# Node loads in seven pieces, one-hots of the early groups in two buffers, and three tiles made in every group of pass 1

## The chip, the cores and the metric

The kernel runs on one core of a Trainium2 chip. Five engines work side by side and meet at semaphores: TensorE (PE; PEld is its weight load), VectorE (DVE), ScalarE (ACT), GpSimd (POOL) and SyncE (SP). SP, ACT and POOL also issue DMAs. The metric is the device time of one execution in microseconds. The kernel before took 1596.27 us in the median of three runs (1592.5, 1596.27 and 1725.1).

## The reference, cut to what matters

Two graph layers over 6250 nodes of 96 features and 100,000 edges, sorted by destination:

```python
# layer 0, one message per edge, gated
edge_input = concat([x[src], edge_attr])                  # 96 + 32
messages = gelu(edge_input @ mW1 + mb1) @ mW2 + mb2
gates = sigmoid(gelu(edge_input @ gW1 + gb1) @ gW2 + gb2)
aggregated = segment_sum(messages * gates, dst)
update = gelu(concat([x, aggregated]) @ uW1 + ub1) @ uW2 + ub2
x = layernorm(x + layernorm(x + update) * ln_g + ln_b)
# layer 1, GCN with self loops
norm = dinv[row] * edge_weight * dinv[col]
out = segment_sum((x @ W)[row] * norm, col) + b
x = layernorm(x + out)
```

## The kernel before, in words

**Groups.** The edges are cut into 98 groups of 1024 (eight tiles of 128). Nodes are cut into 49 blocks of 128.

**Pass 1** walks the groups (function `step1` on each engine). GpSimd gathers the 1024 source rows of a group by eight indirect DMAs (L499) into one of eight slots; it may run eight groups ahead, up to the transposes that free a slot. TensorE transposes a group's rows (L596), multiplies them by the message and gate weights (L621, L624), and sums the gated messages by destination with a one-hot matmul into a window of 80 nodes (L569). ScalarE copies the transposes (L895) and does gelu (L912); VectorE gates the messages, and adds the window to the sums. Beside every second group a block of 128 nodes is updated (`agg`, `upd_in`, `upd_out`, and VectorE's `block1`). These updates read the node rows twice: `x_t` (97 rows of 6272, the features with a row of ones) and `x_nat` (128 partitions, 49 blocks of 96). SP loads both whole, at its start (L433, L434), as the last of the start's loads.

**Pass 2** sums neighbours. A group is handled in one of two ways. 56 of the 98 groups are *gathered*: eight indirect DMAs from the table of pass 1's results and eight one-hot matmuls (L817). The other 42 are *dense*: the edge weights of a group's tile are laid into a matrix of source cell by place, and the group's sum is then 49 matmuls with `x_nat`, without a gather. Such a matrix is made by VectorE's one-hots (`hots`, L1290 and L1294), two matmuls a tile on TensorE, and a copy by ScalarE. For 30 dense groups ("P", *stored*) this happens in pass 1: TensorE's `tile_cells` (L651), ScalarE's `tile_copy` (L953) into one of three buffers `ready_b`, and SP's store of 275 KB to `b_table` (L456); pass 2 loads them in halves (L442), and two of them go through one set of 49 matmuls (L728). The other 12 ("B", *made*) are made in pass 2 itself (L700, L958, sums L722). Pass 2 goes in 28 turns, given by the string `SHAPES`; `TAKES` says how many gathered groups each turn takes in.

**The order of pass 1's tiles.** Groups 2 to 97 make 2 and 3 tiles in turn (`MADE`). In a group TensorE makes the first tile at its start, with three tiles the second between the two halves of the hidden matmuls, and the last at its end. Each ScalarE copy first waits until the store that used the same buffer, three tiles earlier, has landed (`s_stored`). SP issues all of it in one order: it waits for a tile's copy, issues the store, and in every second group writes one finished block to `x1s_early`.

**The early groups.** Four gathered groups are read before all blocks are finished: their rows from the first 39 blocks are gathered, and the rest is added by a small dense part (`early_hots`, `early_cells`, `early_sums`) behind the first two made turns. The four share one buffer of one-hots, so VectorE makes those of one group when TensorE has read the ones before.

Of the kernel before, what the change touches and what calls it, by code (L numbers as in the profile page):

```python
# [5 lines left out]
P = 128  # L6
# [23 lines left out]
TW = TG * WD  # L30
ROW = 14
STARTS = (0, 3, 5, 8, 10, 12)
MIXED = NG // ROW * ROW
# [3 lines left out]
DENSE = [SITES[i] for i in SITE]  # L37
SHAPES = 'P B PP B PP B PP PP B PP B PP B PP B PP PP B PP B PP B PP PP B PP B P'.split()
KIND = [kind for shape in SHAPES for kind in shape]
# [18 lines left out]
BATCHES = NG - CELL_AT  # L58
MADE = (2, 3)
FIRST = [sum(MADE[m % 2] for m in range(n)) for n in range(BATCHES + 1)]  # L60
READY = 3
CELLS = 2 * HW
# [32 lines left out]
TURNS2, PLACE, PARTS = second_pass()  # L95
assert FIRST[BATCHES] == len(STORED) * TG and FIRST[BATCHES] % READY == 0 and not set(EARLY) & set(SITES)
assert all(a + b <= HOTS for a, b in zip(TAKES, TAKES[1:]))
# [5 lines left out]
def gnn_kernel(nc, t, out):  # L103
# [11 lines left out]
    with ctx:  # L115
# [10 lines left out]
        ones_b = sb("ones_b", [P, P], bf16)  # L126
        shared = sb("shared", [P, TG * (CELLS + P)])
        iota_i = shared[:, 2560:2560 + HW].bitcast(i32)
# [54 lines left out]
        hot_low = shared[:, TG * CELLS:TG * (CELLS + P)].rearrange("p (k c) -> p k c", k=TG)  # L183
        RING = sum(MADE)
        ring_place = shared[:, 0:RING * CELLS].rearrange("p (k c) -> p k c", k=2 * RING)
        ring_low = shared[:, RING * CELLS:RING * (CELLS + P)].rearrange("p (k c) -> p k c", k=RING)
        early_place = shared[:, 0:TG * LATE_C].rearrange("p (k c) -> p k c", k=TG)
        early_b = [shared[:, TG * LATE_C + LATE_B * TW * i:TG * LATE_C + LATE_B * TW * (i + 1)] for i in range(2)]
        assert TG * LATE_C + 2 * LATE_B * TW <= TG * CELLS
        early_part_of = {e: part for part, q in enumerate(EARLY_IN) for e in EARLY_IN[q]}  # L190
# [62 lines left out]
        s_wts = sem("s_wts")  # L253
        s_nodes = sem("s_nodes")
        s_const = sem("s_const")
# [165 lines left out]
        def _(sp):  # L421
# [29 lines left out]
            def end1():  # L451
                for n in range(BATCHES):
                    for i in range(FIRST[n], FIRST[n + 1]):
                        p, k = i // TG, i % TG
                        sp.wait_ge(s_tile_out, i + 1)
                        sp.dma_start(b_table[P * p:P * (p + 1), :].rearrange("p (h k x) -> p h k x", h=2, k=TG)[:, :, k, :],  # L456
                                     ready_b[i % READY].rearrange("p (h x) -> p h x", h=2)).then_inc(s_stored[i % READY], 16)
                    b = n // 2 - LAG - 5
                    if n % 2 == 0 and 0 <= b < DONE_B:
                        sp.wait_ge(s_xs, b + 1)  # L460
                        sp.dma_start(x1s_early[P * b:P * (b + 1), :], x_nat[:, b, :]).then_inc(s_early, 16)
                for i in range(READY):
                    sp.wait_ge(s_stored[i], 16 * (FIRST[BATCHES] // READY))
# [20 lines left out]
            with sp.If(hard < 1):  # L484
                end1()

        @block.gpsimd
# [68 lines left out]
        def _(pe):  # L556
# [89 lines left out]
            def tile_cells(i, pair, n, g):  # L646
                if i == FIRST[n]:
                    pe.wait_ge(s_tile_hot, n + 1)
                    pe.wait_ge(s_feat, g + 1)
                for m in range(2):  # L650
                    mm = nc.tensor.matmul(ps_pair[pair][:, m, 0:HW], ring_low[:, i % RING, :], ring_place[:, 2 * (i % RING) + m, :],  # L651
                                          start=True, stop=True)
                mm.then_inc(s_tile_cells, 1)
# [5 lines left out]
            def agg(b, n, added, copied):  # L659

                pe.wait_ge(s_acc, added)
                if isinstance(b, int) and b == 0:
                    pe.wait_ge(s_wts, WTS_LANDED)
                    pe.wait_ge(s_nodes, 32)
                    pe.wait_ge(s_fill, 1)

                wait(pe, s_xstc, copied)
                nc.tensor.matmul(ps_bt[0:ND, 0:P * n], mw2[:, :], acc1[0:ND + 1, ds(P * b, P * n)],
                                 start=True, stop=True).then_inc(s_agg, n)
# [151 lines left out]
            def early_cells(e):  # L821
                wait(pe, s_early_out, e - 1)
                for k in range(TG):
                    if k % (TG // 2) == 0:
                        pe.wait_ge(s_early_hot, 2 * e + 2 * k // TG + 1)
                    c = LATE_C * (k % (TG // 2))
                    mm = nc.tensor.matmul(ps_pair[e % 2][:, k // (TG // 2), c:c + LATE_C], hot_low[:, k, :], early_place[:, k, :],
                                          start=True, stop=True)
                    if k % (TG // 2) == TG // 2 - 1:
                        mm.then_inc(s_early_cells, 1)  # L830
# [235 lines left out]
        def _(dve):  # L1066
# [230 lines left out]
            def early_hots(e, m):  # L1297
                ks = range(TG // 2 * m, TG // 2 * (m + 1))
                first = [es[0] for es in EARLY_IN.values()]
                if e in first:  # L1300
                    dve.wait_ge(s_cells, TG * first.index(e) + TG // 2 * (m + 1))
                else:
                    dve.wait_ge(s_early_cells, 2 * (e - 1) + m + 1)
                t0 = DT0 + TG * e
                for k in ks:
                    nc.vector.tensor_scalar(hot_low[:, k, :], places_ps[:, 0:P], src_low[:, t0 + k:t0 + k + 1],
                                            weight[:, TG * EARLY[e] + k:TG * EARLY[e] + k + 1], ALU.is_equal, ALU.mult)
                shape = [P, TG // 2, LATE_C]
                nc.vector.tensor_tensor(early_place[:, ks[0]:ks[-1] + 1, :], cell[:, t0 + ks[0]:t0 + ks[-1] + 1, 1:2].to_broadcast(shape),
                                        places_ps[:, 0:LATE_C].rearrange("p (o w) -> p o w", o=1).to_broadcast(shape),  # L1310
                                        ALU.is_equal).then_inc(s_early_hot, 1)
# [6 lines left out]
            def tile_hots(n):  # L1318
# [3 lines left out]
                for p in range(tiles[0] // TG, tiles[-1] // TG + 1):  # L1322
                    ks = [i % TG for i in tiles if i // TG == p]
                    r = (TG * p + ks[0]) % RING
                    last = hots(STORED[p], ks, ring_low[:, r:r + len(ks), :], ring_place[:, 2 * r:2 * (r + len(ks)), :])
                last.then_inc(s_tile_hot, 1)

            def dense2(q, m):
                ks = range(TG // 2 * m, TG // 2 * (m + 1))
                i = BUILT.index(q)  # L1330
                if i == 0 and m == 0:
                    for r in range(READY):
                        dve.wait_ge(s_stored[r], 16 * (FIRST[BATCHES] // READY))
                wait(dve, s_cells, TG * (i - 1) + ks[-1] + 1)
# [23 lines left out]
            def block1_sums(firsts, seconds, easy):  # L1358
# [5 lines left out]
                if n_a:  # L1364
                    these = ds(firsts[0], n_a)
                    if isinstance(firsts[0], int) and firsts[0] == 0:
                        dve.wait_ge(s_nodes, 32)
                    dve.wait_ge(s_upd, firsts[-1] + 1)
# [234 lines left out]
```

## Time and profile before

| | |
|---|---|
| median of three runs | 1596.27 us |
| the profiled execution | 1594.25 us, span 1592.5 us |
| TensorE busy | 1410.7 us, 89% of the span |
| GpSimd busy | 1163.7 us, 73% |
| VectorE busy | 1104.0 us, 69% |
| ScalarE busy | 562.0 us, 35% |
| mean DMA rate | 141 GB/s, 224.13 MB |
| chain that ended last | PE 71%, SP's queue 8%, POOL 8%, issue 6% |

Busy shares are means over stages with different limits. GpSimd's instructions are gathers of 0.94 us with 0.30 us between two of them in which it waits for nothing that the profile shows, so it can be at its pace while the page calls it 73% busy. SP's instructions are issues of DMAs; a long one means that the queue could not take it. Matmul records overlap, so the time that a step takes is read from the chain of waits, where each piece is counted once, rather than from the mean of one record. Times below are in microseconds from the start of the span.

### The profile page before, as it was taken

The page shows a single profiled execution, that of the slowest core. Times are in us where ns is not written, and L with a number is a line of the kernel's source. Part 1 is how long each engine was busy: PE and PEld are TensorE (multiplying, and loading weights), DVE is VectorE, ACT ScalarE, POOL GpSimd, SP SyncE. Part 2 cuts the span into 40 slices and gives each one's busy share as a digit, 9 for nine tenths or more (in the row PEclk, how much of TensorE's full clock was granted, in tenths as well). Part 3 has the DMA queues.
Part 4 walks back from the last instruction along what each step waited for, and adds up shares of the span by engine and source line. Part 5 has one row for each costly group of instructions (what it writes and reads, how often), then busy time and mean ns, then how long its engine had stood idle before and what let it go on. Part 6 is the DMA issues. An engine that isn't in the chain of part 4 may idle for free.

```text
span 1592.5 us, 29282 instructions
## 1 busy us (share of the span) xinstructions
PE 1410.7 (89%) x10198; PEld 1277.4 (80%) x10199; DVE 1104.0 (69%) x2930; ACT 562.0 (35%) x988; POOL 1163.7 (73%) x1241
## 2 busy tenths in 40 slices
PE   3415999999999999999999888889999999999996
PEld 2315888888888888888888777778999999899996
DVE  6313888888888888888888787865564554446554
ACT  1103555555555555555555444311101121111110
POOL 7775777777777777777777777765777777777773
PEclk9667999999999999999999999899999999999998
DMA  3423554554554555555555444544465455546631
GB/s 107 124 65 107 137 129 130 147 137 130 141 135 130 142 143 131 145 132 132 145 137 131 129 129 128 149 151 144 157 217 159 158 176 192 165 157 202 227 104 30
DMA packets 141911, 224.13 MB, mean 141 GB/s; under 512 B 47709, under 2 KB 110717, under 8 KB 133983
## 3 DMA queue, kind: packets, MB, share of 16 engines
q1 hardware_dynamic: 91376, 146.96, 26.4%
q0 software_dynamic: 39296, 60.44, 19.4%
q10 hardware_dynamic: 11088, 14.80, 3.3%
q8 instruction: 84, 1.38, 0.4%
q14 instruction: 67, 0.55, 0.1%
HBM read 147.72 MB, written 74.37 MB: 139 GB/s over the span
## 4 chain that ended last, share of the span: by engine, by line
PE 71%; SPq 8%; POOL 8%; issue 6%; ACT 3%; DVE 3%; DVEq 1%; DMA 1%; ACTq 0%
PE ps_hid L624 15%; PE ps_win L569 9%; PE ps_xt L651 8%; POOL rows L499 8%; PE ps_hid L651 6%; SPq L437 6%; PE ps_xt L596 5%; PE ps_xt L728 5%; PE ps_hid L728 5%; PE ps_bt L722 4%; PE ps_hid L621 4%; PE ps_win L817 3%; PE ps_xt L700 2%; PE ps_hid L700 2%; SPq L434 2%
## 5 line engine op out<-in xcount | busy, mean ns | idle before, releaser
L499 POOL DMA_INDIRECT rows<-in_x_nat,idx x782 | 740.6, 947 | 251.4 <-issue 236.5
L499 POOL DMA_INDIRECT rows<-x1s_table,idx x414 | 390.7, 944 | 143.6 <-issue 123.7
L624 PE MATMUL ps_hid<-mats,large 128*128 128x192 f32 x1568 | 322.7, 329 | 0.0
L624 PEld LDWEIGHTS ps_hid<-mats,large 128*128 128x128 f32 x1568 | 269.9, 192 | 13.8 <-issue 1.0
L912 ACT ACTIVATE large<-ps_hid 128x768 f32<-128x768 f32 x196 | 159.1, 811 | 222.5 <-PE ps_hid L624 218.8
L1294 DVE TENSOR_TENSOR shared<-cell,ps_fix 128x1100 f32<-128x1100 f32 (+3 forms) x138 | 212.5, 1540 | 0.0
L596 PE MATMUL ps_xt<-ident,rows 128*96 128x128 f32 x784 | 106.2, 280 | 80.7 <-ACT shared L953 48.8
L651 PE MATMUL ps_xt<-shared 128*128 128x275 f32 x576 | 159.3, 399 | 4.2 <-DVE shared L1294 4.2
L596 PEld LDWEIGHTS ps_xt<-ident,rows 128*96 128x96 f32 x784 | 91.3, 130 | 87.8 <-ACT shared L953 49.1
L569 PEld LDWEIGHTS ps_win<-hot,large 128*98 128x98 f32 x1568 | 146.7, 168 | 16.3 <-issue 13.8
L569 PE MATMUL ps_win<-hot,large 128*98 128x80 f32 x1568 | 154.4, 252 | 4.1 <-DVE acc L1208 2.4
L1510 DVE TENSOR_TENSOR acc<-acc,ps_win 96x80 f32 x98 | 22.9, 234 | 169.5 <-PE ps_win L808 146.6
L621 PE MATMUL ps_hid<-b_split,ones_b 128*128 128x384 bf16 x392 | 129.1, 329 | 5.9 <-DVE step L1149 4.9
L651 PEld LDWEIGHTS ps_xt<-shared 128*128 128x128 f32 x576 | 108.9, 192 | 25.4 <-DVE shared L1294 4.5
L953 ACT ACTIVATE shared<-ps_xt 128x550 f32<-128x550 f32 x144 | 90.7, 630 | 95.5 <-DMA b_table<-shared 50.0
L895 ACT ACTIVATE large<-ps_xt 96x1024 f32<-96x1024 f32 x98 | 100.0, 1020 | 64.0 <-PE ps_xt L596 58.7
L1256 DVE TENSOR_SCALAR ps_fix<-squash 128x8 f32<-128x8 f32 x98 | 16.6, 170 | 149.6 <-ACT squash L933 149.3
L1290 DVE TENSOR_SCALAR shared<-ps_fix,src_low,weight 128x128 f32<-128x128 f32 x336 | 118.7, 402 | 0.3 <-issue 0.3
L728 PE MATMUL ps_hid<-large,x_nat 128*96 128x176 f32 (+1 forms) x784 | 118.0, 307 | 0.0
L728 PE MATMUL ps_xt<-large,x_nat 128*96 128x176 f32 (+1 forms) x784 | 117.7, 307 | 0.0
L953 ACT ACTIVATE shared<-ps_hid 128x550 f32<-128x550 f32 x96 | 60.4, 630 | 156.9 <-PE ps_hid L651 156.9
L728 PEld LDWEIGHTS ps_hid<-large,x_nat 128*96 128x96 f32 x784 | 112.9, 162 | 0.0
(189 smaller groups left out, 2186.0 us busy)
## 6 DMA issues: line engine op xcount, KB each, us to landing
b_table<-shared SPq DMA_DIRECT2D x240, 275.0 KB
large<-b_table SPq DMA_DIRECT2D x60, 1100.0 KB, 5.5
rows<-in_x_nat,idx POOLq DMA_INDIRECT x782
large<-in_edge_t ACTq DMA_DIRECT2D x96, 128.0 KB
rows<-x1s_table,idx POOLq DMA_INDIRECT x414
large<-in_x_t SPq DMA_DIRECT2D x1, 2376.5 KB
out_nodes<-y SPq DMA_DIRECT2D x49, 48.0 KB
x1s_table<-x_nat ACTq DMA_DIRECT2D x45, 48.0 KB
```

The source lines that it names most:

```text
L499: nc.gpsimd.indirect_dma_start(out=rows[slot][:, k, :], out_offset=None, in_=table, in_offset=bass.IndirectOffsetOnAxis(ap=idx[:, TG * g + ...
L569: mm = nc.tensor.matmul(ps_win[0:rws, 0:W], lhs[:, k, :], hot[u][:, k, :], start=(k == 0), stop=(k == TG - 1))
L596: mm = nc.tensor.transpose(ps_xt[m // 4][0:ND, P * (m % 4):P * (m % 4 + 1)], rows[v][:, m, :], ident[:, :])
L621: nc.tensor.matmul(ps_hid[j][:, 0:2 * HC], ones_b[:, :], flat(b1_split[:, :, :]), start=True, stop=False)
L624: mm = nc.tensor.matmul(ps_hid[j][:, HC * q:HC * (q + 1)], feat[u][:, P * m:P * (m + 1)], w1[:, :], start=False, stop=(q == 1))
L651: mm = nc.tensor.matmul(ps_pair[pair][:, m, 0:HW], ring_low[:, i % RING, :], ring_place[:, 2 * (i % RING) + m, :], start=True, stop=True)
L728: mm = nc.tensor.matmul(raw_sums(q), x_nat[:, c, :], stored_cells(q, c), start=(c == 0), stop=(c == NB - 1))
L895: nc.scalar.activation(feat[u][0:ND, :].rearrange("p (m c) -> p m c", m=2), ps_pair[0][0:ND, :, :], ACT.Copy).then_inc(s_feat, 1)
L912: nc.scalar.activation(flat(hid[u][:, 4 * half:4 * half + 4, :]).rearrange("p (j c) -> p j c", j=2), ps_pair[1][:, :, 0:2 * HC], ACT.Gelu) ...
L953: nc.scalar.activation(ready_b[i % READY].rearrange("p (m x) -> p m x", m=2), ps_pair[pair][:, :, 0:HW], ACT.Copy).then_inc(s_tile_out, 1)
L1290: nc.vector.tensor_scalar(low[:, i, :], places_ps[:, 0:P], src_low[:, t0 + k:t0 + k + 1], weight[:, TG * g + k:TG * g + k + 1], ALU.is_equ ...
L1294: return nc.vector.tensor_tensor(place, cells.to_broadcast(shape), places_ps.rearrange("p (o w) -> p o w", o=1).to_broadcast(shape), ALU.i ...
```

## The change

Three things change. (1) The two node loads leave SP's start. They are cut into seven pieces of seven blocks each, with a semaphore for each, and SP issues piece `c` at the start of batch `CHUNK_AT[c]` = 1, 12, 26, 40, 54, 68, 82 (batch n is group n + 2), ahead of that batch's stores; TensorE and VectorE wait for the piece that a block lies in. (2) Every group of pass 1 from the third on makes three tiles: 288 instead of 240, so 36 groups are stored, 8 are made in pass 2, and 54 instead of 56 are gathered. `SHAPES` has 27 turns, 17 of them of two stored groups instead of 14. (3) The early groups get two buffers each for their two kinds of one-hots, and `early_hots` waits only for the made turn's cells.

```diff
-ROW = 14
-STARTS = (0, 3, 5, 8, 10, 12)
+ROW = 24
+STARTS = (0, 3, 5, 8, 10, 12, 14, 16, 18, 20, 22)
...
-SHAPES = 'P B PP B PP B PP PP B PP B PP B PP B PP PP B PP B PP B PP PP B PP B P'.split()
+SHAPES = 'P B PP PP B PP PP B PP PP PP B PP PP B PP PP B PP PP PP B PP PP B PP P'.split()
...
-MADE = (2, 3)
+MADE = (3, 3)
...
-TAKES = (0, 0, 3, 2, 3, 3, 2, 3, 2, 1, 3, 3, 2, 0, 3, 2, 3, 1, 0, 3, 2, 3, 2, 1, 0, 3, 3, 3)
+TAKES = (0, 0, 2, 3, 3, 1, 3, 2, 2, 1, 3, 0, 3, 1, 3, 1, 3, 2, 3, 3, 2, 2, 2, 1, 3, 3, 2)
...
+CHUNK = 7
+CHUNKS = NB // CHUNK
+CHUNK_AT = [max(1, 2 * CHUNK * c - 2) for c in range(CHUNKS)]
...
+        def nodes_landed(eng, b, n, every):
+            if isinstance(b, int):
+                for c in range(CHUNKS):
+                    if (every and b == 0) or (not every and CHUNK * c in range(b, b + n)):
+                        eng.wait_ge(s_nodes[c], 32)
...
-            sp.dma_start(x_t[:, :], t["x_t"]).then_inc(s_nodes, 16)
-            sp.dma_start(x_nat[:, :, :], t["x_nat"].rearrange("(b p) c -> p b c", p=P)).then_inc(s_nodes, 16)
+            def nodes(c):
+                b = slice(CHUNK * c, CHUNK * (c + 1))
+                sp.dma_start(x_t[:, P * CHUNK * c:P * CHUNK * (c + 1)], t["x_t"][:, P * CHUNK * c:P * CHUNK * (c + 1)]).then_inc(s_nodes[c], 16)
+                sp.dma_start(x_nat[:, b, :], t["x_nat"].rearrange("(b p) c -> p b c", p=P)[:, b, :]).then_inc(s_nodes[c], 16)
...
             def end1():
                 for n in range(BATCHES):
+                    for c in range(CHUNKS):
+                        if CHUNK_AT[c] == n:
+                            nodes(c)
                     for i in range(FIRST[n], FIRST[n + 1]):
...
             def early_hots(e, m):
                 ks = range(TG // 2 * m, TG // 2 * (m + 1))
-                first = [es[0] for es in EARLY_IN.values()]
-                if e in first:
-                    dve.wait_ge(s_cells, TG * first.index(e) + TG // 2 * (m + 1))
-                else:
-                    dve.wait_ge(s_early_cells, 2 * (e - 1) + m + 1)
+                dve.wait_ge(s_cells, TG * (early_part_of[e] + 1))
```

SP's queue around the end of the start; `in_x_t` and `in_x_nat` are the node rows in HBM, `b_table` the stored matrices. Before:

```order
L432 DMA large<-in_edge_t 32x1024
L433 DMA large<-in_x_t 97x6272
L434 DMA x_nat<-in_x_nat 128x49x96
L437 DMA x1s_early<-y 128x96
L483 TENSOR_LOAD steer
L483 ISA x2
L484 COMPARE_AND_BRANCH
L456 DMA b_table<-shared 256x1x275 x37
```

And now:

```order
L446 DMA large<-in_edge_t 32x1024
L454 DMA x1s_early<-y 128x96
L503 TENSOR_LOAD steer
L503 ISA x2
L504 COMPARE_AND_BRANCH
L476 DMA b_table<-shared 256x1x275 x3
L450 DMA large<-in_x_t 97x896
L451 DMA x_nat<-in_x_nat 128x7x96
L476 DMA b_table<-shared 256x1x275 x33
```

The two loads stood ahead of the first store; now the first three stores are ahead of the first piece, and the stores of the next group stand right behind it. The other six pieces lie in the same way between the stores of two groups.

TensorE in an even group of pass 1, from its hidden matmuls (`ps_hid`) on; L651, now L675, is a tile, L596, now L619, the transposes of the next group. Before:

```order
L621 MATMUL ps_hid<-b1_split,ones_b 128x384
L624 MATMUL ps_hid<-mats,large 128x192 x2
L596 MATMUL ps_xt<-ident,rows5 96x128 x8
L762 MATMUL ps_bt<-ident,x_nat 96x128
L569 MATMUL ps_win<-hot0,large 98x80 x8
```

And now:

```order
L644 MATMUL ps_hid<-b1_split,ones_b 128x384
L647 MATMUL ps_hid<-mats,large 128x192 x2
L675 MATMUL ps_xt<-shared 128x275 x2
L786 MATMUL ps_bt<-ident,x_nat 96x128
L592 MATMUL ps_win<-hot0,large 98x80 x8
```

A second tile stands between the halves, where the transposes of the next group were; those follow behind the second half, as they did in the odd groups.

## Rows read from the trace of the kernel before

**Rows 1.** SP's queue in order of time, the start: start us, us, what

```profile
12.13 28.38 SPq L434 DMA_DIRECT2D x_nat<-in_x_nat  x1
40.55 88.66 SPq L437 DMA_DIRECT2D x1s_early<-y  x1
```

**Rows 2.** Engines in order of time, the start; in brackets the idle time before

```profile
54.91 0.94 POOL L499 DMA_INDIRECT rows<-in_x_nat,idx  x1 [0.30 <-issue]
...
124.80 0.94 POOL L499 DMA_INDIRECT rows<-in_x_nat,idx  x1 [0.30 <-issue]
...
134.43 0.63 ACT L953 ACTIVATE shared<-ps_xt 128x550 f32<-128x550 f32 x1 [50.02 <-DMA b_table<-shared]
...
135.11 1.94 PE L596 MATMUL ps_xt<-ident,rows 128*96 128x128 f32 x8 [48.84 <-ACT shared L953]
```

**Rows 3.** The chain of waits, 120 to 185 us: start us, us, what

```profile
130.20 4.15 DMA b_table<-shared
...
149.20 0.93 PE ps_xt L651 x4
...
158.42 0.93 PE ps_xt L651 x4
...
167.53 0.93 PE ps_xt L651 x4
```

**Rows 4.** Busy time by stretch: us, busy (instructions) by engine, clock, DMA share, GB/s

```profile
100.00:150.00 50.00, 14.75 (x85) 12.62 (x86) 10.60 (x21) 7.26 (x11) 29.27 (x32) 0.59 0.31 82
500.00:555.00 55.00, 52.38 (x359) 46.43 (x358) 46.73 (x118) 29.14 (x51) 41.59 (x45) 1.00 0.52 137
```

**Rows 5.** Who waited for whom, GpSimd to 160 us: total us, times, longest

```profile
POOL rows L499 <- PE ps_xt L596: 11.6, 1, 11.6
```

**Rows 6.** Engines in order of time, the end of pass 1

```profile
993.58 0.94 POOL L499 DMA_INDIRECT rows<-in_x_nat,idx  x1 [0.30 <-issue]
...
1002.62 1.04 PE L596 MATMUL ps_xt<-ident,rows 128*96 128x128 f32 x8
```

**Rows 7.** GpSimd in order of time, first and last gather of pass 2's table

```profile
1042.28 0.94 POOL L499 DMA_INDIRECT rows<-x1s_table,idx  x1 [7.55 <-DMA x1s_table<-x_nat]
...
1568.07 0.94 POOL L499 DMA_INDIRECT rows<-x1s_table,idx  x1 [0.30 <-issue]
```

**Rows 8.** Busy time by stretch, around one wait of TensorE in pass 2

```profile
1362.70:1366.40 3.70, 0.00 (x0) 0.00 (x0) 0.00 (x0) 0.00 (x0) 2.79 (x4) 1.00 0.84 329
1366.60:1370.00 3.40, 3.40 (x21) 3.40 (x22) 0.00 (x0) 0.00 (x0) 2.48 (x4) 0.50 0.18 34
```

**Rows 9.** Who waited for whom, TensorE from 1040 us

```profile
PE ps_win L817 <- DMA rows<-x1s_table,idx: 3.8, 1, 3.8
PE ps_hid L827 <- DVE shared L1309: 3.5, 4, 1.2
```

**Rows 10.** DMA issues: queue, count, KB each, median us from issue to landing

```profile
large<-b_table SPq DMA_DIRECT2D x60, 1100.0 KB, 5.5
...
idx<-in_src_t SPq DMA_DIRECT2D x1, 8.0 KB, 1.7
```

**Rows 11.** Groups of instructions by line and shape: count, busy us, mean ns

```profile
L1290 DVE TENSOR_SCALAR shared<-ps_fix,src_low,weight 128x128 f32<-128x128 f32 x336 | 118.7, 402 | 0.3 <-issue 0.3
...
L1294 DVE TENSOR_TENSOR shared<-cell,ps_fix 128x1650 f32<-128x1650 f32 x36 | 67.2, 1866 | 0.0
```

**Rows 12.** The chain of waits: one made turn and one stored

```profile
1410.36 0.96 PE ps_xt L700 x4
...
1417.65 4.06 PE ps_win L817 x48
...
1429.81 2.16 PE ps_hid L728 x14
...
1439.84 2.70 PE ps_win L817 x32
...
1449.55 0.96 PE ps_hid L700 x4
```

More of the change, by code:

```diff
@@ L58 @@
 BATCHES = NG - CELL_AT
-MADE = (2, 3)
-FIRST = [sum(MADE[m % 2] for m in range(n)) for n in range(BATCHES + 1)]
+MADE = (3, 3)
+FIRST = [sum(MADE[m % len(MADE)] for m in range(n)) for n in range(BATCHES + 1)]
+MOST = max(MADE)
 READY = 3
+SPILLS = [len(range(r, FIRST[BATCHES], READY)) for r in range(READY)]
 CELLS = 2 * HW
 EARLY_IN = {BUILT[0]: (0, 1), BUILT[1]: (2, 3)}
-TAKES = (0, 0, 3, 2, 3, 3, 2, 3, 2, 1, 3, 3, 2, 0, 3, 2, 3, 1, 0, 3, 2, 3, 2, 1, 0, 3, 3, 3)
+TAKES = (0, 0, 2, 3, 3, 1, 3, 2, 2, 1, 3, 0, 3, 1, 3, 1, 3, 2, 3, 3, 2, 2, 2, 1, 3, 3, 2)
 HOTS = 6
@@ L95 @@
 TURNS2, PLACE, PARTS = second_pass()
-assert FIRST[BATCHES] == len(STORED) * TG and FIRST[BATCHES] % READY == 0 and not set(EARLY) & set(SITES)
+assert FIRST[BATCHES] == len(STORED) * TG and not set(EARLY) & set(SITES)
 assert all(a + b <= HOTS for a, b in zip(TAKES, TAKES[1:]))
@@ L126, in gnn_kernel @@
         ones_b = sb("ones_b", [P, P], bf16)
-        shared = sb("shared", [P, TG * (CELLS + P)])
+        shared = sb("shared", [P, max(TG * (CELLS + P), 2 * TG * (LATE_C + P) + 2 * LATE_B * TW, 2 * MOST * (CELLS + P) + READY * CELLS)])
         iota_i = shared[:, 2560:2560 + HW].bitcast(i32)
@@ L183, in gnn_kernel @@
         hot_low = shared[:, TG * CELLS:TG * (CELLS + P)].rearrange("p (k c) -> p k c", k=TG)
-        RING = sum(MADE)
+        RING = 2 * MOST
         ring_place = shared[:, 0:RING * CELLS].rearrange("p (k c) -> p k c", k=2 * RING)
         ring_low = shared[:, RING * CELLS:RING * (CELLS + P)].rearrange("p (k c) -> p k c", k=RING)
-        early_place = shared[:, 0:TG * LATE_C].rearrange("p (k c) -> p k c", k=TG)
-        early_b = [shared[:, TG * LATE_C + LATE_B * TW * i:TG * LATE_C + LATE_B * TW * (i + 1)] for i in range(2)]
-        assert TG * LATE_C + 2 * LATE_B * TW <= TG * CELLS
+        EARLY_B = 2 * TG * LATE_C
+        EARLY_LOW = EARLY_B + 2 * LATE_B * TW
+        early_place = [shared[:, TG * LATE_C * i:TG * LATE_C * (i + 1)].rearrange("p (k c) -> p k c", k=TG) for i in range(2)]
+        early_low = [shared[:, EARLY_LOW + TG * P * i:EARLY_LOW + TG * P * (i + 1)].rearrange("p (k c) -> p k c", k=TG) for i in range(2)]
+        early_b = [shared[:, EARLY_B + LATE_B * TW * i:EARLY_B + LATE_B * TW * (i + 1)] for i in range(2)]
         early_part_of = {e: part for part, q in enumerate(EARLY_IN) for e in EARLY_IN[q]}
@@ L253, in gnn_kernel @@
         s_wts = sem("s_wts")
-        s_nodes = sem("s_nodes")
+        s_nodes = [sem(f"s_nodes{c}") for c in range(CHUNKS)]
         s_const = sem("s_const")
@@ L461, in end1 @@
                         sp.dma_start(x1s_early[P * b:P * (b + 1), :], x_nat[:, b, :]).then_inc(s_early, 16)
-                for i in range(READY):
-                    sp.wait_ge(s_stored[i], 16 * (FIRST[BATCHES] // READY))
+                for r in range(READY):
+                    sp.wait_ge(s_stored[r], 16 * SPILLS[r])
                 sp.wait_ge(s_win, NG)
@@ L485, in _ @@
                 end1()
+            with sp.Else():
+                for c in range(CHUNKS):
+                    nodes(c)
         @block.gpsimd
@@ L649, in tile_cells @@
                     pe.wait_ge(s_feat, g + 1)
+                r = MOST * (n % 2) + i - FIRST[n]
                 for m in range(2):
-                    mm = nc.tensor.matmul(ps_pair[pair][:, m, 0:HW], ring_low[:, i % RING, :], ring_place[:, 2 * (i % RING) + m, :],
+                    mm = nc.tensor.matmul(ps_pair[pair][:, m, 0:HW], ring_low[:, r, :], ring_place[:, 2 * r + m, :],
                                           start=True, stop=True)
@@ L663, in agg @@
                     pe.wait_ge(s_wts, WTS_LANDED)
-                    pe.wait_ge(s_nodes, 32)
                     pe.wait_ge(s_fill, 1)
+                nodes_landed(pe, b, n, added == NG and isinstance(b, int) and b == 0)
                 wait(pe, s_xstc, copied)
@@ L826, in early_cells @@
                     c = LATE_C * (k % (TG // 2))
-                    mm = nc.tensor.matmul(ps_pair[e % 2][:, k // (TG // 2), c:c + LATE_C], hot_low[:, k, :], early_place[:, k, :],
+                    mm = nc.tensor.matmul(ps_pair[e % 2][:, k // (TG // 2), c:c + LATE_C], early_low[e % 2][:, k, :], early_place[e % 2][:, k, :],
                                           start=True, stop=True)
@@ L1323, in tile_hots @@
                     ks = [i % TG for i in tiles if i // TG == p]
-                    r = (TG * p + ks[0]) % RING
+                    r = MOST * (n % 2) + TG * p + ks[0] - FIRST[n]
                     last = hots(STORED[p], ks, ring_low[:, r:r + len(ks), :], ring_place[:, 2 * r:2 * (r + len(ks)), :])
@@ L1332, in dense2 @@
                     for r in range(READY):
-                        dve.wait_ge(s_stored[r], 16 * (FIRST[BATCHES] // READY))
+                        dve.wait_ge(s_stored[r], 16 * SPILLS[r])
                 wait(dve, s_cells, TG * (i - 1) + ks[-1] + 1)
@@ L1365, in block1_sums @@
                     these = ds(firsts[0], n_a)
-                    if isinstance(firsts[0], int) and firsts[0] == 0:
-                        dve.wait_ge(s_nodes, 32)
+                    nodes_landed(dve, firsts[0], n_a, not easy)
                     dve.wait_ge(s_upd, firsts[-1] + 1)
```

4 lines of the change are left out of this document (2 added, 2 removed).

## The prediction

> **What bounds the kernel now.** I read the start first, in order of time. The queue SP issues the load of `x_nat` at 12.13 us, and that instruction lasts 28.38 us; its next one, a small write, lasts 88.66 us more, to 129.21 [rows 1]. SP issues the stores of the finished tiles too, so none left before 130.20 [rows 3]. What follows is seen on the engines: three tiles fill the three waiting buffers, ScalarE's copy of the fourth waits 50.02 us for a store, and TensorE 48.84 us for that copy [rows 2]. In the stretch from 100 to 150 us TensorE is busy 14.75 us of 50, at a mean clock of 0.59 [rows 4].
>
> Then I asked what this start costs at the end of pass 1. GpSimd issues one gather after another: the starts 54.91 and 124.80 us are 56 gathers apart, 1.248 us each, so a group of eight takes 9.98 us [rows 2]. TensorE needs less: the first tile of an odd group starts at 149.20, of the even one behind it at 158.42, of the next at 167.53 us, 9.22 and 9.11, in the mean 9.165 us [rows 3]. So TensorE, which loses the start, catches up with GpSimd by the end: GpSimd's last gather of pass 1 starts at 993.58, TensorE's last transposes at 1002.62 [rows 6]. GpSimd itself stood still for 11.6 us at the start, its eight slots being full [rows 5]. **So the TensorE stall of 49 us is worth only some 12 us at the end of pass 1**; the gathers set that end.
>
> In pass 2 the two are level. GpSimd's x1s gathers run from 1042.28 to 1569.0 [rows 7]: 526.7 us for 414, of which 516.7 is pitch. TensorE waited for their rows 3.8 us in all [rows 9].
>
> **The change part by part.** *The start.* The two loads are gone from SP's start, so stores leave at once. Gain: TensorE follows the gathers from the first groups. The last gather of group 4 starts at 54.91 us [rows 2]; with 0.94 us of issue and about 2 us of landing (an estimate, from the 1.7 us of a small load [rows 10]) TensorE stands at group 4's transposes at 58 us, where before it came there after the stall.
>
> *Three tiles in every group.* Odd groups had three, even groups two; now all have three. A tile takes 0.93 us on TensorE's chain [rows 3]; two groups then go from 18.33 to 19.26 us: 9.63 us a group. That is below the 9.98 us of the gathers, so this alone costs nothing: the gathers cover it. VectorE gets half a tile more a group, 0.5 x (0.402 + 1.866 / 3) = 0.51 us [rows 11], on 46.73 us per six groups (7.79 each) [rows 4]: 8.30 of 9.63, no bound. ScalarE's half copy of 0.63 us [rows 2] lies in its idle time. If TensorE falls behind the gathers, that cover is gone and 0.47 us a group is paid in full.
>
> *Seven node pieces among the stores.* This is the term on which the sum turns. Each piece (97x896 of `x_t`, seven blocks of `x_nat`) is issued just ahead of the first store of its group. Whole, the two loads held the first store behind them from 12.13 us to 134.35 (130.20 + 4.15 [rows 1, 3]): 122.2 us, so a seventh holds one for 17.5 us; with 1.7 us for what each transfer costs anew [rows 10], a store behind a piece lands about 19.2 us after the piece is issued. The piece leaves just as the first copy of its group runs, and that copy's buffer is wanted again by the first copy of the next group, an even group of 10.04 us later (9.11 + 0.93). ScalarE therefore waits about 9.2 us, in line ahead of its gelu, and TensorE with it, less some 0.7 us of matmuls that are already issued: 8.5 us. After an idle stretch of 3.7 us TensorE ran 3.4 us at a granted 0.50, the 1.2 GHz level, before 1.00 came back [rows 8]; that costs 1.7 us of work, and these waits are longer. **So 10.2 to 10.4 us a piece, seven times, 73 us.** The bounds: nothing, if the store passes the piece, or the piece goes several times faster, as the 1100 KB loads of pass 2 do in 5.5 us [rows 10]; 13 us, if the clock stays down twice as long. I take 10.4, since the same two transfers on the same queue are its nearest rows.
>
> The Trainium skill, "DMA: Bandwidth & Descriptors", section "Why a DMA increments its semaphore by 16 and not by 1", says that a transfer is spread over the largest number of engines, at most 16, that divides the slowest dimension; 97 rows would then stay on one engine, whole or in pieces, which speaks against this change. The trace agrees so far as the store right behind these loads landed last, at 134.35 us. By that rule the seventh holds and the sum below stands; if a piece spread like the loads of pass 2, the sum would be that of the first rival.
>
> *Pass 1 summed.* Each piece puts TensorE back 10.4 us, and until the next it regains only 14 x 0.35 = 5 us on the gathers, so it stays behind them: 58 + 93 x 9.63 + 73 = 1026.6 us for the last transposes, against 1002.62: **+24**. The gathers alone would allow 993.58 - 11.6 = 982 for the last issue and 985 for the transposes.
>
> *Pass 2.* TensorE, by turns at full clock: a made turn lasts 1410.36 to 1429.81 with three gathered groups of 4.06 us in it, so 15.4 us; a turn of two stored groups 1429.81 to 1449.55 with 2.70 us, so 17.0 [rows 12]. Four made turns go (-61.6), three stored turns come (+51.0), two gathered groups of 1.35 go (-2.7). Nine of the stored turns now follow another stored turn instead of three; I count 1 us less for each of the six more, since a made turn's end is not waited for. That is an estimate; nothing or 2 us for it would make the term below -17 or -29. The one-hots in two buffers take 3.5 us of waits away [rows 9]; their work hides under the sums of the made turn, and what is late next is ScalarE's copy. Sum: -61.6 + 51.0 - 2.7 - 6 - 3.5 = -23. GpSimd: 16 gathers fewer, 16 x 1.248 = -20. The lesser of two level engines counts, and a part of its 10 us of waits goes: **-22**. The 48 more stores and six more unit loads lie beside the matmuls, DMA being at 0.52 in pass 1 [rows 4]; if a unit came late, the stored turns would wait for it.
>
> **The sum** against the profiled span of 1592.5 us: +24 - 22 = +2, 1594.7, and with the 1.75 us around the span **1597 us**. The profiled execution took 1594.25, the median of the runs shown is 1596.27, so this is the same time as before.
>
> **The rivals.** *The stores are not held.* A piece costs nothing or less than 5 us, which TensorE regains from the gathers before the next: pass 1 ends at 985, -17.6, and with -22 the span is 1553, 1555 us in all. For it: the pieces are only 690 KB, and SP issues each early. Against it: the first store at 130.20 took 4.15 us right behind these very loads [rows 3]. Halfway, at 7 us a piece, it is 1573. Chance 0.22.
>
> *VectorE becomes the bound of pass 1, which is slower.* It makes three tiles in the even groups, where the block updates lie already. Were the group 9.96 instead of 9.63 us, 93 groups would add 31 us: 1628. It decides from 0.33 us a group on, if the pieces cost what I say. For it: 86% busy, with waits on ScalarE's tanh in between; against it: 1.3 us a group are left to it, by the sum above. Chance 0.13, 1615 to 1640.
>
> *Pass 2 gives nothing*, because a unit comes late in the new runs of three stored turns, with 22 us back: 1619. The load of 5.5 us [rows 10] against a half turn of 8 us speaks against it. Chance 0.10.
>
> **How the numbers follow.** My case has 0.55, with its own range of 1580 to 1615. What a measurement of this kernel can tell from no change is 2%, 32 us: below 1564 is faster, above 1628 slower. Faster: most of the first rival, 0.17. Slower: most of the second, part of the third and the upper edge of 13 us a piece (1615, more with either), 0.15. Within: 0.68. The range of 8 in 10 goes from 1558, which takes in most of the first rival, to 1632.
>
> **What will show it.** Right: TensorE idle about 9 us once in the group after each of the seven pieces, put down to ScalarE's tile copy or the store, with a stretch of the lower clock behind each; GpSimd without its 11.6 us stall; the last transposes of pass 1 near 1027 us; group periods of 9.63 us between pieces; x1s gathers over some 500 us. Wrong: the last transposes near 985 mean that stores pass the pieces; group periods near 9.98 with no waits on copies mean the same; periods over 9.8 between pieces mean another bound; TensorE waiting in stored turns means late units.

## The result, and the profile after

The changed kernel takes 1612.6 us (median; 1608.8 to 1615.4), the kernel before 1593.5 in the same comparison: a ratio of 1.0121, 95% interval 1.0104 to 1.0138. That is inside the 2% that count as no change and inside the range of the prediction, 15.6 us above its 1597. By the interval it is slower, by some 17 to 22 us. The profiled execution took 1608.53 us, 4 us under the median, with a span of 1606.7.

The two marks that cut the span at the end of pass 1 stand at 1002.62 [rows 6] and 1592.5 us before. After the change TensorE's transposes, in order of time, read:

```profile
1006.59 1.04 PE L619 MATMUL ps_xt<-ident,rows 128*96 128x128 f32 x8
...
1025.62 1.04 PE L619 MATMUL ps_xt<-ident,rows 128*96 128x128 f32 x8
...
1044.65 1.04 PE L619 MATMUL ps_xt<-ident,rows 128*96 128x128 f32 x8
```

The last ones of pass 1 are 42.0 us later than before; from there to the end of the span it is 562.05 us where it was 589.9, 27.8 less. So +42.0 - 27.8 = +14.2 us of span: the change loses in pass 1 what it wins in pass 2, and more. The same rows give the pace where nothing holds TensorE: 1025.62 - 1006.59 and 1044.65 - 1025.62 are 19.03 each, 9.515 us a group.

Where pass 1 loses, the waits from 60 to 1060 us show (who waits for whom: total us, times, longest):

```profile
ACT shared L977 <- DMA b_table<-shared: 89.5, 7, 14.8
PE ps_xt L675 <- ACT shared L977: 80.9, 7, 13.3
POOL rows L522 <- PE ps_xt L619: 0.6, 2, 0.3
```

Seven waits of ScalarE's tile copy for a store, and seven of TensorE for that copy: one for each piece of node loads. What GpSimd lost at the start, 11.6 us [rows 5], is 0.6. The second piece, SP, ScalarE and TensorE in order of time:

```profile
178.57 0.51 SPq L476 DMA_DIRECT2D b_table<-shared  x1
178.89 0.63 ACT L977 ACTIVATE shared<-ps_xt 128x550 f32<-128x550 f32 x1 [0.35 <-PE ps_xt L675]
179.12 0.52 SPq L450 DMA_DIRECT2D large<-in_x_t  x1
179.69 3.83 SPq L451 DMA_DIRECT2D x_nat<-in_x_nat  x1
181.39 0.63 ACT L977 ACTIVATE shared<-ps_xt 128x550 f32<-128x550 f32 x1
183.56 21.19 SPq L476 DMA_DIRECT2D b_table<-shared  x5
187.60 0.63 ACT L977 ACTIVATE shared<-ps_hid 128x550 f32<-128x550 f32 x1 [1.32 <-PE ps_hid L675]
200.66 0.63 ACT L977 ACTIVATE shared<-ps_xt 128x550 f32<-128x550 f32 x1 [12.43 <-DMA b_table<-shared]
201.35 2.20 PE L675 MATMUL ps_xt<-shared 128*128 128x275 f32 x4 [11.22 <-ACT shared L977]
```

Three copies (178.89, 181.39, 187.60) fill the three buffers. The fourth would have come 0.98 us behind the third, as 178.89 came behind 177.91 a group earlier, at 188.6; it waits for the store of the first, which lands at some 200.6 us, 21.4 us after the piece was issued at 179.12. In the chain of waits (start us, us, what) the stretch is one row:

```profile
183.56 17.00 DMA b_table<-shared
```

Behind it the clock is low (busy time by stretch; the figure ahead of the DMA share is the granted clock):

```profile
200.70:204.50 3.80, 3.15 (x9) 2.55 (x10) 0.00 (x0) 2.19 (x5) 2.83 (x3) 0.50 0.44 121
204.60:214.00 9.40, 8.55 (x57) 7.44 (x56) 5.63 (x9) 5.12 (x10) 7.18 (x8) 1.00 0.49 123
```

What a piece costs is read from the distance of the pieces. The second, third and seventh, SP in order of time:

```profile
179.12 0.52 SPq L450 DMA_DIRECT2D large<-in_x_t  x1
...
325.23 0.53 SPq L450 DMA_DIRECT2D large<-in_x_t  x1
...
911.99 0.57 SPq L450 DMA_DIRECT2D large<-in_x_t  x1
```

From the second to the seventh that is 146.6 us a piece in the mean (146.1 to 147.0); 14 groups at 9.515 are 133.2, so a piece costs 13.4 us. TensorE's wait is 80.9 / 7 = 11.6 us in the mean of all seven, but the first, at the start, has 13.3 of them and the other six 11.3 each. The 2.1 us left of the 13.4 are near what half the clock costs: behind these six waits it stands at 0.50 for some 3 to 4.5 us.

### The profile page after: what moved, and what is told of

Read it like the earlier page. It is cut to its first block, busy times and chain, and to the rows that moved or that the text cites. A ratio compares the mean times of both kernels' runs of the same rounds, so it can differ in the third digit from the quotient of the medians.

```text
span 1606.7 us, 29313 instructions
## 1 busy us (share of the span) xinstructions
PE 1426.8 (89%) x10142; PEld 1301.8 (81%) x10143; DVE 1115.0 (69%) x2967; ACT 572.3 (36%) x1006; POOL 1148.6 (71%) x1225
## 4 chain that ended last, share of the span: by engine, by line
PE 80%; DMA 8%; DVE 4%; ACT 3%; issue 3%; SPq 1%; POOL 1%; DVEq 0%; ACTq 0%; POOLq 0%
PE ps_hid L647 15%; PE ps_xt L675 11%; PE ps_hid L752 8%; PE ps_xt L752 8%; DMA b_table<-shared 8%; PE ps_win L592 8%; PE ps_hid L675 5%; PE ps_xt L619 5%; PE ps_win L841 5%; PE ps_bt L746 4%; PE ps_hid L644 4%; PE ps_hid L724 2%; PE ps_xt L724 2%; PE ps_bn L710 1%; ACT large L919 1%
## 5 line engine op out<-in xcount | busy, mean ns | idle before, releaser
L522 POOL DMA_INDIRECT rows<-x1s_table,idx x398 | 375.7, 944 | 156.2 <-issue 119.5
L675 PE MATMUL ps_xt<-shared 128*128 128x275 f32 x768 | 218.7, 408 | 89.1 <-ACT shared L977 80.9
L675 PEld LDWEIGHTS ps_xt<-shared 128*128 128x128 f32 x768 | 146.6, 195 | 117.7 <-ACT shared L977 82.9
L1318 DVE TENSOR_TENSOR shared<-cell,ps_fix 128x1650 f32<-128x1650 f32 (+3 forms) x136 | 221.4, 1628 | 0.0
L977 ACT ACTIVATE shared<-ps_xt 128x550 f32<-128x550 f32 x192 | 121.0, 630 | 148.9 <-DMA b_table<-shared 89.5
L752 PE MATMUL ps_hid<-large,x_nat 128*96 128x176 f32 x882 | 142.2, 317 | 1.9 <-DMA large<-b_table 1.9
L752 PE MATMUL ps_xt<-large,x_nat 128*96 128x176 f32 (+1 forms) x980 | 142.9, 301 | 0.0
L752 PEld LDWEIGHTS ps_hid<-large,x_nat 128*96 128x96 f32 x882 | 134.8, 162 | 2.2 <-DMA large<-b_table 2.2
L752 PEld LDWEIGHTS ps_xt<-large,x_nat 128*96 128x96 f32 x980 | 136.4, 162 | 0.0
L675 PE MATMUL ps_hid<-shared 128*128 128x275 f32 x384 | 108.5, 404 | 0.0
```

The costliest lines, as they stand in the source:

```text
L522: nc.gpsimd.indirect_dma_start(out=rows[slot][:, k, :], out_offset=None, in_=table, in_offset=bass.IndirectOffsetOnAxis(ap=idx[:, TG * g + ...
L752: mm = nc.tensor.matmul(raw_sums(q), x_nat[:, c, :], stored_cells(q, c), start=(c == 0), stop=(c == NB - 1))
L977: nc.scalar.activation(ready_b[i % READY].rearrange("p (m x) -> p m x", m=2), ps_pair[pair][:, :, 0:HW], ACT.Copy).then_inc(s_tile_out, 1)
L1318: return nc.vector.tensor_tensor(place, cells.to_broadcast(shape), places_ps.rearrange("p (o w) -> p o w", o=1).to_broadcast(shape), ALU.i ...
```

## The experiments

The theory after the result: an `x_t` piece of 97 rows goes over one DMA engine, the stores behind it on SP's queue wait for that engine, and three buffers cover only one group of that. The rivals: `x_nat`, or SP's 3.83 us of issuing it, is what holds; a piece has a fixed price; or three tiles a group are too much for pass 1 and the waits only hide it. Every ratio is to the kernel before, with its 95% interval; "last transposes" are those of pass 1.

**Ninety-six rows.**

```diff
+ sp.dma_start(x_t[ND:ND + 1, :], t["x_t"][ND:ND + 1, :])      # once, at the start
- sp.dma_start(x_t[:, piece], t["x_t"][:, piece])
+ sp.dma_start(x_t[0:ND, piece], t["x_t"][0:ND, piece])
```

> The changed kernel, but each x_t piece brings 96 rows; the 97th row of x_t (ones) is loaded once, at the start. x_nat stays in the same seven pieces. Theory (a piece of 97 rows goes through one DMA engine and holds the stores behind it for some 20 us): the seven waits of ScalarE's tile copy, 89.5 us in all, go; the gathers then set the pace, the last transposes of pass 1 fall from 1044.7 to 985-995 us and the time to 1545-1560 us. Rival A (the x_nat pieces, or SP's 3.8 us of issuing them, hold the stores): the seven waits stay at 10 us or more each, 1600-1615 us. Rival B (three tiles in every group are too much for VectorE or TensorE, the waits only hide it): the waits go, but the last transposes stay above 1015 us, 1580 us or more.

Measured: 1554.3 us, 0.9770 (0.9753 to 0.9786); last transposes at 991.76, span 1552.3. The waits of ScalarE for stores and the DMA issues (KB each, median us from issue to landing):

```profile
ACT shared L979 <- DMA b_table<-shared: 1.9, 1, 1.9
```

```profile
large<-in_x_t SPq DMA_DIRECT2D x7, 336.0 KB, 5.3
x_nat<-in_x_nat SPq DMA_DIRECT2D x7, 336.0 KB, 6.2
```

The same bytes less one row land in 5.3 us, and the 89.5 us of waits fall to 1.9. What SP's queue moves in 2 us shows why (packets, MB, share of 16 engines' time). In the changed kernel, inside the hold, from 190 to 192 us:

```profile
q1 hardware_dynamic: 10, 0.04, 4.6%
```

And with 96 rows, behind the second piece, from 168 to 170 us:

```profile
q1 hardware_dynamic: 399, 0.39, 72.6%
```

One engine of 16 is 6.25%: with 97 rows the queue moves no more than one engine can, although stores of 275 KB wait in it. Both rivals fall: `x_nat` is still in pieces, three tiles still in every group. This version beats both kernels.

**Forty-nine pieces.**

```diff
- CHUNK = 7
+ CHUNK = 1
```

> The changed kernel with 49 pieces of one block in place of 7 pieces of seven blocks; x_t keeps its 97 rows. Theory (the length of a hold against the lead of three finished copies decides): a hold of some 3 us instead of 21 lies under the 9.5 us that three copies last, so no wait of ScalarE's copy above 2 us, last transposes at 985-1000 us, 1545-1565 us. Rival A (a piece has a fixed price whatever its size): 49 times some 13 us, 2000 us or more. Rival B (what is held is held, whatever the number of pieces): waits of some 90 us in all stay, 1605-1620 us.

Measured: 1553.2 us, 0.9765 (0.9743 to 0.9787); one wait of 5.2 us for a store in all of pass 1, where none above 2 was expected, last transposes at 991.99. The 97 rows are still there; cut into holds shorter than a group they cost nothing here, as the last transposes come when they do with 96 rows (991.76).

**The pieces undone.**

```diff
- CHUNK = 7
+ CHUNK = NB          # one piece, issued where the loads stood before the change
```

> The changed kernel with its node loads whole and at the start again, as before the change; three tiles in every group, the new turns of pass 2 and the early one-hots stay. Theory: the stall at the start is back (group 4's transposes near 135-140 us, GpSimd's 11.6 us too), no stall later; at 9.515 us a group TensorE does not catch up with the gathers: 137 + 93 x 9.515 = 1022 us for the last transposes, then 562 us: 1580-1592 us, so 20-30 us faster than the changed kernel. Rival (the pieces are worth their price, something else eats pass 1): slower than the changed kernel, 1625 us or more.

Measured: 1586.5 us, 0.9970 (0.9957 to 0.9982). Last transposes at 1022.13 where 1022 was expected, span 1585.7. One wait, at the start:

```profile
ACT shared L975 <- DMA b_table<-shared: 56.0, 1, 56.0
POOL rows L520 <- PE ps_xt L617: 13.8, 1, 13.8
```

So the pieces made the change slower: 1606.7 against 1585.7 us of span. One wait of 56 us costs less than seven pieces at 13.4 us each.

**The kernel before with 96 rows and one.**

```diff
- sp.dma_start(x_t[:, :], t["x_t"])
+ sp.dma_start(x_t[ND:ND + 1, :], t["x_t"][ND:ND + 1, :])
+ sp.dma_start(x_t[0:ND, :], t["x_t"][0:ND, :])
```

> The kernel before, with x_t as 96 rows and one row, both still whole and at the start; nothing else is changed. Theory: the first stores no longer land at 134 us but near 55-65 us, TensorE's stall of 49 us at the start and GpSimd's of 11.6 us go, and since the gathers set the end of pass 1 only some 12-17 us of it come back: 1576-1584 us. Rival (x_nat's long issue on SP is what holds the stores): the stall stays near 40-50 us and the time at 1590-1596 us.

Measured: 1580.5 us, 0.9931 (0.9914 to 0.9947), last transposes at 989.52. No wait of ScalarE for a store and none of GpSimd for a slot is left, so the stall of the start [rows 2] was the 97 rows from the first. It was worth 13.1 us at the end of pass 1 (1002.62 to 989.52), where the prediction had some 12.

**Both: loads whole, at the start, in 96 rows and one.**

```diff
- CHUNK = 7
+ CHUNK = NB          # one piece, issued where the loads stood before the change
- sp.dma_start(x_t[:, piece], t["x_t"][:, piece])
+ sp.dma_start(x_t[0:ND, piece], t["x_t"][0:ND, piece])         # the row of ones by itself
```

> The changed kernel with its node loads whole and at the start, x_t as 96 rows and one row. Theory (the 97 rows alone hold the stores; pieces are not needed): no stall of tile copies at the start or later, the gathers set the pace as in the run with pieces of 96 rows: last transposes near 992 us, 1548-1560 us. Rival (4.8 MB loaded at once hold the first stores whatever their rows): a stall of 20 us or more before group 5, GpSimd's slots fill, 1565-1580 us.

Measured: 1555.0 us, 0.9763 (0.9744 to 0.9781), last transposes at 992.64: as good as 96 rows in pieces. Pieces are not needed. By spans the rows alone are worth 13.9 us in the kernel before (1592.5 to 1578.6) and 32.5 in the changed one with whole loads (1585.7 to 1553.2): at 9.165 us a group TensorE caught up most of the stall [rows 3], at 9.515 it does not. With 96 rows in both, the rest of the change, three tiles in every group and the two buffers, is worth 25.5 us (1580.5 to 1555.0).

**The early one-hots back in one buffer** (on the kernel with pieces of 96 rows).

```diff
- early_low, early_place: [buffer 0, buffer 1], used by e % 2
+ early_low, early_place: [buffer 0] * 2
- dve.wait_ge(s_cells, TG * (early_part_of[e] + 1))
+ the first of a part waits for s_cells, the second for s_early_cells of the one before
```

> The changed kernel with x_t pieces of 96 rows, and the early one-hots back in one buffer with their old waits. Theory: TensorE waits again for the one-hots of the second and the fourth early group, some 2 us each, and nothing hides it: 1556-1559 us, 3-5 us more than with two buffers. Rival (the gathered rows set the pace there and the wait is hidden): 1553-1555 us, no difference.

Measured: 1560.1 us, 0.9809 (0.9786 to 0.9833); span 1558.0, 5.7 us above that with two buffers (6.7 from the last transposes to the end), where 3 to 5 were expected. Two waits of TensorE stand in pass 2 that the other run lacks:

```profile
PE ps_hid L853 <- DVE shared L1335: 3.5, 4, 1.2
PE ps_win L843 <- DMA rows<-x1s_table,idx: 1.8, 1, 1.8
```

3.5 us are those of [rows 9]; the 1.8 for gathered rows come back with them.

**The `x_t` pieces on ScalarE's DMA queue.**

```diff
  def tile_copy(i, pair):
+     if i == FIRST[CHUNK_AT[c]]: act.dma_start(x_t[:, piece], t["x_t"][:, piece])
```

> The changed kernel with its x_t pieces of 97 rows issued by ScalarE, on its own DMA queue; x_nat pieces and stores stay on SP's. Theory (a store waits only behind what its own queue issued before it; another queue's packets take turns with it): a store beside a piece lands 3-6 us after its issue instead of 21, the waits of ScalarE's copy for stores fall below 3 us each, 1550-1565 us. Rival (the one DMA engine is busy whichever queue fed it): seven waits of 10 us or more stay, 1600-1615 us.

Measured: 1606.6 us, 1.0090 (1.0069 to 1.0110), and eight waits for stores, 83.2 us: the expectation was wrong. A store landed 21.2 us after the piece (issued at 177.15, the copy goes at 198.33). The packets of a stretch of 2 us inside that hold, by queue (packets, MB, share of 16 engines' time; q10 is ScalarE's queue, q1 SP's, q0 GpSimd's gathers):

```profile
q0 software_dynamic: 66, 0.10, 32.1%
q10 hardware_dynamic: 11, 0.04, 5.0%
q14 instruction: 1, 0.01, 1.0%
q1 hardware_dynamic: 11, 0.00, 0.8%
```

The two queues pass 11 packets each, the big ones of `x_t` and the small ones of `x_nat`, as they would one for one in turn; together they come to 5.8% of 16 engines, where one engine is 6.25%. The store stands behind `x_nat` in SP's queue, so in this reading it waits for both, and the run does not tell the theories apart. Two more take `x_nat` out of the way.

**`x_nat` whole at the start, the `x_t` pieces on ScalarE's queue.**

```diff
+ sp.dma_start(x_nat[:, :, :], t["x_nat"])            # at the start
- nodes(c)                                           # SP: x_t piece, x_nat piece
  def tile_copy(i, pair):
+     if i == FIRST[CHUNK_AT[c]]: act.dma_start(x_t[:, piece], t["x_t"][:, piece])
```

> The changed kernel with x_nat loaded whole at the start and the x_t pieces of 97 rows issued by ScalarE on its own DMA queue, so that SP's queue holds only stores from then on. Theory A (a DMA engine takes its queues in turn, packet by packet: where x_t's and x_nat's packets were counted together there were 11 of the one queue to 11 of the other, and a store behind x_nat therefore waited for both): a store has few packets on that engine and passes, it lands 4-7 us after its issue, no wait of ScalarE's copy above 3 us, last transposes at 992-1000 us, 1552-1565 us. Theory B (an engine ends one queue's transfer before it serves the other queue): seven waits of 10 us or more, 1600-1612 us.

Measured: 1555.7 us, 0.9787 (0.9756 to 0.9819), last transposes at 990.44. ScalarE's queue and copies around the second piece, in order of time:

```profile
166.81 0.30 ACTq L974 DMA_DIRECT2D large<-in_x_t  x1
167.37 0.63 ACT L977 ACTIVATE shared<-ps_xt 128x550 f32<-128x550 f32 x1 [0.30 <-PE ps_xt L672]
...
176.14 0.63 ACT L977 ACTIVATE shared<-ps_hid 128x550 f32<-128x550 f32 x1 [1.32 <-PE ps_hid L672]
178.99 0.63 ACT L977 ACTIVATE shared<-ps_xt 128x550 f32<-128x550 f32 x1 [2.22 <-DMA b_table<-shared]
182.60 0.63 ACT L977 ACTIVATE shared<-ps_xt 128x550 f32<-128x550 f32 x1 [2.28 <-DMA b_table<-shared]
```

The longest wait for a store is 2.9 us, 97 rows or not, and theory B falls. Theory A has the waits and the time right, but not the landing: the copy at 178.99 takes the buffer of the one that ran from 167.37 to 168.00, three copies before, so that store took some 11 us and not 4 to 7. Why it took longer than that was not tried, so turns alone are not shown to be all of it. The 11 us, against some 20 behind a piece on the store's own queue (the next run), lie under the lead of three buffers but for 2 to 3 us.

**`x_nat` whole at the start, the `x_t` pieces where they were.**

```diff
+ sp.dma_start(x_nat[:, :, :], t["x_nat"])            # at the start
- sp.dma_start(x_nat[:, b, :], t["x_nat"][:, b, :])   # out of each piece
```

> The changed kernel with x_nat loaded whole at the start; only the seven x_t pieces of 97 rows stay on SP's queue among the stores. Theory (x_nat's share of that one DMA engine is part of the hold): the store lands some 17-18 us after the piece in place of 21.4, the seven waits of TensorE fall from 11.6 to about 8 us, 1583-1595 us. Rival (x_t alone makes the hold): 21 us and 11 us as before, 1606-1616 us.

Measured: 1599.7 us, 1.0054 (1.0036 to 1.0073): between the two expectations. The store lands 20.0 us after the piece (178.38 to 198.39), and seven waits stay:

```profile
PE ps_xt L675 <- ACT shared L977: 72.4, 7, 11.7
```

10.3 us each for 11.6. So `x_nat` has some 1.4 us of the 21.4, and `x_t` alone makes nearly all of the hold.

**Two ready buffers in place of three.**

```diff
- READY = 3
+ READY = 2
```

> The changed kernel with two buffers of finished tile copies in place of three; all else stays. Theory (a hold costs what is left of it after the lead of the ready copies): a third of the lead, some 3.2 us, is gone, so each of the seven waits of ScalarE's copy grows from 12.8 to about 16 us and the last transposes come at 1065-1070 us: 1630-1640 us. Rival (the wait is set by SP's issue or by the node data itself): no difference, 1606-1616 us.

Measured: 1617.8 us, 1.0155 (1.0136 to 1.0175): more than the changed kernel by some 5 us, not by 22: the expectation was wrong. ScalarE's seven long waits are 14.2 us in the mean, where about 16 was expected and the changed kernel has 12.8; TensorE's total 89.6 us, 12.8 each in place of 11.6. I had taken the lead of a buffer as a third of a group. The copies are not evenly spaced: 178.89, 181.39, 187.60, and the next at 188.6. The third copy, which waits now, comes only 1 us before the fourth; the 1.2 us more a piece is that.

**The piece one or two stores later.** If spacing decides, moving the piece inside its group must change its price.

```diff
- if CHUNK_AT[c] == n: nodes(c)                       # ahead of the group's first store
+ if CHUNK_AT[c] == n and i == FIRST[n] + 2: nodes(c) # ahead of its third (1: second)
```

> The changed kernel with each piece of node loads issued two stores later: ahead of the third tile's store of its group in place of the first's. Theory: a piece holds the first store behind it until some 21.4 us after its own issue, and the copy that waits for this store is the one three tiles on. With copies 2.5, 6.2 and 1.0 us apart (181.39 behind 178.89, 187.60, then 188.6 where nothing held), the held copy would now come at 197.3 us and the store lands at 182.6 + 21.4 = 204.0: a wait of 6.7 us in place of 12.1, seven times. That is 38 us less in pass 1: last transposes near 1007 us, 1568-1582 us. Rival (a piece has one price wherever it stands in a group): 1606-1617 us.

> The same with the piece one store later, ahead of the second tile's store. Theory: the piece leaves at 178.89 + 0.63 + 0.6 = 180.1 us, the store behind it lands at 201.5 us, the copy that waits for it would come at 191.1: a wait of 10.4 us in place of 12.1, 12 us less in all: 1594-1606 us. Rival (one price wherever it stands): 1606-1617 us.

Measured: ahead of the third store 1579.5 us, 0.9925 (0.9908 to 0.9941), last transposes at 1016.67, so 28 us less in pass 1, where 38 were expected; ahead of the second 1608.65, 1.0098 (1.0077 to 1.0119), which cannot be told from the changed kernel and lies where the rival had it. TensorE's waits in pass 1, of the first of these and of the second:

```profile
PE ps_hid L644 <- ACT shared L977: 51.1, 7, 8.3
```

```profile
PE ps_xt L619 <- ACT shared L977: 69.8, 7, 10.6
```

That is 7.3 and 10.0 us each, for 11.6. A fixed price falls; the first gave 4.3 us a piece and not 5.4. The second row has its wait as expected, 1.6 us less, though not its time. The clock behind it stays low for longer than the 3.8 us above:

```profile
202.00:208.60 6.60, 5.78 (x21) 4.86 (x22) 2.50 (x5) 3.29 (x7) 4.98 (x6) 0.50 0.31 85
```

It ran 6.6 us at 0.50 here. Read in steps of 0.2 us, the clock stays low for 6.8 to 9.4 us behind each of this run's seven waits, and for 3.2 to 5.6 us in the changed kernel: some 4 us more at half the clock, worth some 2 us, so what the shorter wait gave, the clock took. Why it stays low for longer here was not tried.

The runs side by side, in us (times are medians from several comparisons, in which the kernel before took 1591.1 to 1593.5; pass 2 is from the last transposes to the end):

| kernel | time | last transposes | pass 2 |
|---|---|---|---|
| before | 1593.5 | 1002.62 | 589.9 |
| changed | 1612.6 | 1044.65 | 562.1 |
| pieces of 96 rows | 1554.3 | 991.76 | 560.5 |
| 49 pieces of 97 rows | 1553.2 | 991.99 | 560.3 |
| whole loads, 97 rows | 1586.5 | 1022.13 | 563.6 |
| whole loads, 96 rows and one | 1555.0 | 992.64 | 560.6 |
| before, 96 rows and one | 1580.5 | 989.52 | 589.1 |
| pieces on ScalarE's queue, x_nat whole | 1555.7 | 990.44 | 561.2 |

## Why the prediction came out as it did

**The mechanism was the forecast's, not all of its sizes.** Three things that it named as signs are in the rows: seven waits put down to the tile copy and its store, the clock at 0.50 behind each, GpSimd without its stall (0.6 us). Group periods between pieces are 9.515 us for 9.63, the x1s gathers last from 1082.36 to 1585.67 (1584.73 + 0.94), 503 us for some 500. The first rival (stores are not held), that of VectorE and that of a late unit are out: the waits are there, the pace is under 9.63, and the waits for units in pass 2 come to 1.9 us:

```profile
PE ps_hid L752 <- DMA large<-b_table: 1.9, 1, 1.9
```

**The price of a piece was too small**, and that is the term which made the miss: 13.4 us for 10.4. The step that failed is its wait, 11.3 us for 8.5; the clock's part, 13.4 - 11.3 = 2.1 us, came out near the 1.7. In the second piece the copy waits 12.1 us (188.6 to 200.66) for 9.2: the store landed 21.4 us after the piece and not 19.2, and the buffer was wanted 9.5 us after the piece (179.12 to 188.6) and not 10.04. TensorE waits some 0.9 us less than the copy (11.22), as I had taken off 0.7. The seventh of the whole hold, 17.5 us, took `x_t` and `x_nat` as one transfer; the runs put some 20.0 on `x_t` and 1.4 on `x_nat`. Why 97 packets in a row take 20 and not 17.5 us was not tried apart. The 13.4 lie just above the 13 us that I had put as the upper bound, and that bound was for another cause, a clock that stays down twice as long.

**The start was too early.** Group 4's transposes come at 64.51 us, not 58. Another wait took the place of the store's:

```profile
PE ps_xt L675 <- DVE shared L1318: 8.3, 1, 8.3
```

VectorE's first one-hots are not ready when the first tile is due, at 48.05 us. The kernel before has the same wait (4.2 us), and its stall of 49 us comes later and hid it. I had looked at the gathers alone.

**The pace was a little better than forecast**, 93 x (9.515 - 9.63) = -10.7 us. What is left between 64.51 and 1044.65, behind 93 groups at 9.515, is 95.2 us for the seven pieces, where I had 73: six at 13.4 and the first, with its longer wait, at some 15. Together 6.5 - 10.7 + 22.2 = +18.0 us, by which 1044.65 misses 1026.6.

**Pass 2 gave 27.8 us, not 22.** The second buffer of the early one-hots is worth 5.7 us by spans and 6.7 from the last transposes on, not 3.5, since the rows that come behind wait less too. No run divides the other 2.6 to 3.6 us; they may lie in what I had counted as 1 us a stored turn behind another, an estimate that had 29 as the upper end of the whole term.

**What was luck.** The range held in part because two misses went against each other: pass 1 came out 18 us worse than forecast and pass 2 some 6 better. Without the second the time would have been about 1618 us, outside the 1580 to 1615 of my own case, though inside the whole range.

**The rule and the rows.** The Trainium skill, "DMA: Bandwidth & Descriptors", section "Why a DMA increments its semaphore by 16 and not by 1", says that a transfer runs on the largest number of engines, at most 16, that divides its slowest dimension; by that, 97 rows lie on one engine and 96 on sixteen. The runs agree: 5.3 us to land with 96 rows, stores held for 21.4 with 97, and no more than one engine's share of the time in the hold. The same page of the Trainium skill, section "Queues, rings and completion order", says that each engine takes its queues in turn, packet by packet. The 11 packets of either queue agree, and the run with the stores alone on their queue does so far as no wait is above 2.9 us; the store's 11 us in it are more than I had made of that rule.

## What to carry to other kernels

A load of 97 rows held what was queued behind it for some 20 us, where one of 96 rows landed in 5.3: cut the odd row off, or give the transfer a queue on which nothing urgent waits, before you spread it in pieces. The price of a hold is its length less the time until the held buffer is next wanted, and what the clock takes behind the wait; so read that time from the spacing of the very copies, not from a mean. Cut below it, the hold cost nothing here. A stall at the start may be caught up later, and a change that uses up the reserve (here 9.165 to 9.515 us a group, of the gathers' 9.98) makes the same stall dear.

## What the hardware showed that I had not expected

- How much one row of 97 decides: 1612.6 us with it in the pieces, 1554.3 with it loaded by itself.
- SP's issue of an `x_nat` piece took 3.83 us right behind a 97-row piece on its own queue (3.2 to 4.8 in six of the seven, 0.60 in the first), and 0.44 us behind one of 96 rows:

```profile
165.93 0.44 SPq L453 DMA_DIRECT2D x_nat<-in_x_nat  x1
```

- Six stalls of 10.9 to 11.7 us in the changed kernel were followed by 3.2 to 4.4 us at a granted 0.50, and the seven of 8.8 to 10.6 us with the piece one store later by 6.8 to 9.4, so a shorter stall can cost as much as a longer one.
